# Delta rule: the products of two merges taken block by block on the diagonal of the array

## The edit

At levels 4 and 5 each product is replaced by one for each diagonal block of size w = 2s: four 32 x 32 blocks at level 4, two 64 x 64 blocks at level 5. A block's operands lie on its own partitions, and its result is written to the same partitions and columns of the bank. Results outside the diagonal blocks of the left product are no longer written in that step. What reads the banks is unchanged.

```diff
                 for t in range(4):
                     c = 4 * gr + t
+                    w = 2 << lv
                     if lv < LEVELS - 1:
-                        last = pe.matmul(bank[b][:, t * P:(t + 1) * P], MB[:, par, c, 0, :], XX[:, c, :], start=True, stop=True)
+                        for k in range(P // w):
+                            r = slice(k * w, (k + 1) * w)
+                            last = pe.matmul(bank[b][r, t * P + k * w:t * P + (k + 1) * w], MB[r, par, c, 0, r], XX[r, c, r],
+                                             start=True, stop=True)
...
                     to = bank[4][:, t * P:(t + 1) * P].rearrange("p (w b s) -> p w b s", w=2, s=s)
-                    pe.matmul(to[:, 0], YY[:, par, c, :], PM[:, c, :].rearrange("p (b r s) -> p b r s", r=2, s=s)[:, :, 0, :],
-                              start=True, stop=True)
-                    last = pe.matmul(to[:, 1], PM[:, c, :], YY[:, par, c, :].rearrange("p (b r s) -> p b r s", r=2, s=s)[:, :, 1, :],
-                                     start=True, stop=True)
+                    for k in range(P // (2 * s)):
+                        r = slice(2 * s * k, 2 * s * (k + 1))
+                        pe.matmul(to[r, 0, k], YY[r, par, c, r], PM[r, c, 2 * s * k:2 * s * k + s], start=True, stop=True)
+                    for k in range(P // (2 * s)):
+                        r = slice(2 * s * k, 2 * s * (k + 1))
+                        last = pe.matmul(to[r, 1, k], PM[r, c, r], YY[r, par, c, 2 * s * k + s:2 * s * (k + 1)],
+                                         start=True, stop=True)
                 last.then_inc(full[4], 1)
```

## The computation

```python
def step(S, inp):
    qt, kt, vt, gt, bt = inp
    S = S * gt[..., None]
    pred = jnp.einsum('bhk,bhkv->bhv', kt, S)
    delta = (vt - pred) * bt[..., None]
    S = S + kt[..., None] * delta[:, :, None, :]
    o = jnp.einsum('bhk,bhkv->bhv', qt, S)
    return (S, o)
```

## Baseline

| | |
|---|---|
| median of 3 runs | 1941.19 us (1941.03 to 1942.9) |
| profiled execution | 1936.57 us, span 1934.5 us |
| TensorE, matmul | 1641.7 us busy, 85%, 9192 instructions |
| TensorE, weight load | 1132.3 us, 59% |
| VectorE | 1380.4 us, 71% |
| ScalarE | 1011.6 us, 52% |
| granted TensorE clock | 0.925 of full speed |

### Its profile

One profiled execution on the slowest core, in us unless ns is written; L12 is line 12 of the kernel. 1 busy time (PEld: TensorE's weight loads), 2 busy tenths in 40 slices (PEclk: granted clock), 3 DMA queues, 4 the chain that ended last, 5 costly groups with the idle time before them and its releaser, 6 DMA issues. The chain is left out here.

```text
span 1934.5 us, 29605 instructions
## 1 busy us (share of the span) xinstructions
PE 1641.7 (85%) x9192; PEld 1132.3 (59%) x9192; DVE 1380.4 (71%) x3762; ACT 1011.6 (52%) x2720; POOL 39.5 (2%) x33
## 2 busy tenths in 40 slices
PE   5777777689687966998999999999999999988678
PEld 2333444354233524776787777777777877777434
DVE  6847999830882238888888888888888888884121
ACT  1015888860100144686667667766776686663210
POOL 0000000000000000000000000000000000000000
PEclk9889899959788978999999999999999999998589
DMA  2022001000101020111110111011101111110010
GB/s 95 0 80 53 9 10 50 1 1 0 72 0 71 1 76 25 42 35 29 51 55 10 54 53 52 16 53 49 50 17 52 54 34 30 44 27 9 1 48 22
DMA packets 83976, 69.18 MB, mean 36 GB/s; under 512 B 58592, under 2 KB 72544, under 8 KB 82544
## 3 DMA queue, kind: packets, MB, share of 16 engines
q1 hardware_dynamic: 83824, 67.30, 11.5%
HBM read 58.32 MB, written 6.98 MB: 34 GB/s over the span
## 5 line engine op out<-in xcount | busy, mean ns | idle before, releaser
L803 PE MATMUL bank<-arena 128*128 128x128 f32 (+1 forms) x1792 | 259.5, 291 | 26.4 <-DVE arena L1506 13.7
L803 PEld LDWEIGHTS bank<-arena 128*128 128x128 f32 (+1 forms) x1792 | 231.0, 188 | 58.9 <-issue 25.1
L592 PE MATMUL bank<-xt,arena 128*128 128x512 f32 (+2 forms) x384 | 198.7, 676 | 61.2 <-DVE arena L1279 43.9
L1448 DVE SCALAR_TENSOR_TENSOR arena<-arena 128x1024 f32<-128x1024 f32 x144 | 184.2, 1279 | 34.2 <-ACT arena L1044 33.4
L752 PE MATMUL bank<-xt,arena 128*128 128x512 f32 x384 | 185.5, 615 | 5.1 <-ACT arena L1036 3.7
L1506 DVE COPY_PREDICATED arena<-arena,bank 128x512 f32<-128x512 int32 x160 | 184.2, 1170 | 0.0
L592 PEld LDWEIGHTS bank<-xt,arena 128*128 128x128 f32 (+2 forms) x384 | 76.9, 207 | 176.5 <-issue 159.2
L1526 DVE TENSOR_TENSOR arena<-arena 128x512 f32<-128x512 f32 x224 | 156.3, 698 | 6.3 <-PE bank L803 5.5
L977 ACT ACTIVATE arena<-arena 128x128 f32<-128x128 f32 x256 | 99.7, 390 | 30.8 <-DVE arena L1381 30.8
L752 PEld LDWEIGHTS bank<-xt,arena 128*128 128x128 f32 x384 | 70.8, 200 | 67.6 <-issue 67.6
L1043 ACT COPY arena<-bank 128x512 f32<-128x512 f32 x96 | 56.6, 589 | 90.5 <-PE bank L752 90.5
(11 more groups left out here) (167 smaller groups left out, 3439.0 us busy)
## 6 DMA issues: line engine op xcount, KB each, us to landing
arena<-zero_scratch SPq DMA_DIRECT2D x29, 512.0 KB, 4.2
arena<-d_w SPq DMA_DIRECT2D x16, 519.0 KB, 6.1
arena<-beta_scratch SPq DMA_DIRECT2D x16, 512.0 KB, 5.3
arena<-f_up SPq DMA_DIRECT2D x2, 1408.0 KB, 6.7
arena<-w_scratch SPq DMA_DIRECT2D x2, 1376.0 KB, 6.1
arena<-f_idx SPq DMA_DIRECT2D x2, 1072.0 KB, 10.1
w_scratch<-arena SPq DMA_DIRECT2D x2, 1072.0 KB, 4.0
arena<-a_wq SPq DMA_DIRECT2D x16, 128.0 KB, 2.6
```

The source lines that it names most:

```text
L592: last = pe.matmul(bank[2 * w + n % 2][0:rows, :], (WU if f < 2 else WU1R)[:, w, k, m * P:m * P + rows], XT[:, k, hf * HALF:(hf + 1) * HAL ...
L803: last = pe.matmul(to, KL[:, par, c * P:c * P + rows], rhs, start=True, stop=True)
L1448: dve.scalar_tensor_tensor(out=CT[:, x], in0=RAW[:, x, 3 - j:3 - j + S], scalar=DW[:, par, tap:tap + 1], in1=CT[:, x], op0=ALU.mult, op1=A ...
```

## On the chip

Faster: a run takes 1.5% less time than it did.

The kernel takes 1909.07 us (median of 4 runs, 1906.06 to 1913.03) against 1941.11 us before (4 runs): a ratio of 0.9845, 95% interval 0.9822 to 0.9867, so 30 us faster by the ratio (32 between the two medians). The profiled execution has a span of 1907.2 us against 1934.5.

What follows compares the result with a forecast made beforehand. The prediction took TensorE to bound the delta rule: 10.9 us a head falls to 3.6 + 5.4 = 9.0, 30 us over 16 heads, of which two thirds, 20 us, count, giving 1921 us, range 1898 to 1962.

Steps and rivals of the forecast that it cites:

- products on different rows and columns of the array overlap: Merges at 16 and 32: blocks on other rows and columns overlap, as attention scores do at 37.5 ns a record.
- TensorE limits the delta rule: Delta rule: TensorE is the fullest engine, busy 802 of 850 us, so time taken off it should mostly reach the end.
- Blocks cost 37.5 ns a record at 64x64 and 28 ns at 32x32, a head 9.0 us instead of 10.9: Merges at 32 and 16: 96 records cost 3.6 us and 192 cost 5.4 us, 1.9 us less a head.
- Two thirds of the freed time reach the end: Whole kernel: of 30 us freed over 16 heads, 20 us come through; VectorE at 87% and fixed waits take some back.
- Blocks that write one bank might not overlap, and a head would pay 16.9 us: Merges at 16 and 32: one-bank blocks cost 50 and 76 ns, 96 us more, 2037 us; slower had chance 0.27.
- ScalarE and VectorE do the same work: Delta rule: ScalarE and VectorE read the same banks in the same shapes as before; no size given.

## Looking back

### Why the prediction was right, and where its steps missed

The prediction was 1921 us in a range of 1898 to 1962, and faster; the kernel takes 1909. The main cause is the one that it named: products on different rows and columns of the array overlap, which takes 5.6 us of TensorE off every head (10.9 to 5.3 us, from start to start). It is shown by issuing the same block products with each block's four chunks in a row: at the full clock a head's block products then cost 10.2 us, and the kernel took 2056 us instead of 1909, at a lower clock as well (0.88 instead of 0.99 in the delta rule). Size and number of the products were the same.

- *TensorE limits the delta rule.* Right in the main for the kernel before: its busy time per pair of heads falls by 8.3 us and the pair by 4.2 (132.3 to 128.2 us). It became less so as the change went on: the merge at 16 in blocks took 4.6 us of busy time and 3.1 us off the pair, the merge at 32 another 3.7 and only 1.0.
- *Blocks cost 37.5 ns a record at 64x64 and 28 ns at 32x32, a head 9.0 us instead of 10.9.* Mis-sized. They take 31 to 32 ns and 10 to 11 ns, and a head pays 5.3 us. The first figure came from attention scores that move 128 columns where these move 32 or 64; but as 32 and 64 moving columns take the same time here, the columns are not shown to be the reason. The second had no row and was too cautious by nearly three times. In the Trainium skill, the page "TensorEngine Tiling (Array Packing)", section "Key Properties", says that different tiles run weight loads and matmuls in parallel. The trace agrees: 10 to 11 ns when the blocks alternate, 23 to 27 ns when one block is used in a row (clock 1.00 and 0.98).
- *Two thirds of the freed time reach the end.* Failed: 90 us were freed and 30 came through, a third. The two misses offset each other, 20 us forecast and 30 measured, so that the time came out close is luck in part.
- *Blocks that write one bank might not overlap, and a head would pay 16.9 us.* This way to a loss fell: at the merge at 16 four row groups write one bank at 10 to 11 ns a record. The page "TensorEngine Tiling (Array Packing)" of the Trainium skill, section "Gotcha 1: PSUM Pressure", says that different row tiles cannot access one bank at the same time. Here such blocks, which write different partitions, are not held to the 23 to 27 ns of one block in a row; whether two of them write in the same moment, and whether separate banks would be faster, no run shows. Even with one block in a row a head would pay 10.2 us and not 16.9, so the prices of this rival, 76 and 50 ns, were too high.
- *ScalarE and VectorE do the same work.* Right: 113.7 us of VectorE per pair (114.3 before), 91.2 of ScalarE (91.5).

Where the other 60 us went is shown in part. More than half went into waits: TensorE's idle time per pair rose from 7.3 to 11.5 us, 34 us over 16 heads. Over 13 heads the idle time in front of its matmuls rose from 48 to 76 us: from 17.5 to 26.9 before predict, the first step of a chunk's recursion on the state, from 13.8 to 21.9 before update, the last, and from 10.6 to 21.1 before the full products that build the triangular system. In one place the update stands 1.35 us for a copy that ScalarE starts late, behind a table load and an activation of another head. A smaller part went with the clock: three of six pairs ran at 0.97, at 128.6 us instead of 127.7. And at the full clock TensorE's busy time fell by 9.1 us per pair (124.3 to 115.2), where 2 x 5.6 were counted from start to start; that difference, 17 us over 16 heads, stays open. The gain also falls off: the merge at 16 in blocks alone brought 22 us for 3.2 us of TensorE a head, the merge at 32 some 7 to 8 more for 2.4.

Taking further work away from one engine hardly helps. Leaving out most of a convolution step, 48 us of VectorE, gave 7 us; leaving out the squares that are summed of the output, 31 us of ScalarE, gave 9, both gains within the runs' spread; both cuts together gave 10. Leaving out three quarters of the remaining block products gave nothing, with the clock at 0.94 to 0.97. That the fixed order of the engines' lists holds the time is what these add up to; it is argued, and no rearranged list was tried.

### What to carry to other kernels

Block-diagonal products can be taken block by block, if neighbouring instructions go to different rows and columns: here the order of two loops was worth 147 us, of which the pace at the full clock makes up some 80 (10.2 against 5.3 us a head) and the rest came with a lower clock. Price such blocks from a row in which blocks alternate and not from one block used in a row, and look for a row of the same block size: 32x32 blocks took a third of the time of 64x64 ones, whether they moved more columns or fewer. Count on less than the freed time where other engines take turns with the one relieved: here a third came through, and the second step of the same kind brought less than the first.

### What the hardware showed that was not expected

Records at 32x32 that went from block to block started every 10 to 11 ns, each with its own weight load. The page "TensorE: Matmul & The Clock Gate" of the Trainium skill, section "Wait — 56ns, not 53.3ns?", gives about 25 ns as the least distance from start to start. With one 32x32 block used in a row the trace has 23 to 27 ns; the alternating records are closer, and for them the measurement decides.

TensorE's clock fell in a stretch where the records show it busy without a gap. With one 32x32 block used many times in a row (1295.0 to 1298.2 us in that trace), it was busy 3.20 of 3.20 us and its clock then stood at 0.50 of full speed, 1.2 GHz, for some 13 us, also through 128-row matmuls, until it rose again to 2.4 GHz. In the change itself the same number of block records, alternating, left it at 0.97 to 1.00 over a pair of heads.
